# Splitting the state's normalisation by rows around the last square root, and the later summed taps into one-tap pieces on GpSimd

## What was changed

ScalarE normalises rows 0 to 3 of the first 11 images, takes the last two images' square root, then normalises rows 1 to 15 of the last two images, then rows 4 to 15 of the first 11. Before, it took 7 whole images, the root, 4 whole images, and the last two. VectorE waits for the later rows at step 4. The later sweeps' summed taps are made in twelve pieces of one tap (128x128), one behind the copy of each of steps 4 to 15, where there were three instructions of 128x512.

```diff
-COLUMNS_BEFORE_ROOT = 7
+FIRST_ROWS = 4
+PAIRS_FROM = 4
@@ gpsimd
-            def add_pairs(d):
+            def add_pairs(d, first, stop):
                 w = taps(d).rearrange("c (k o) -> c k o", o=C)
-                nc.gpsimd.tensor_tensor(w_pairs[:, d], w[:, 1::2, :], w[:, 2::2, :], ALU.add).then_inc(s_wp, 1)
+                nc.gpsimd.tensor_tensor(w_pairs[:, d, first:stop, :], w[:, 2 * first + 1:2 * stop:2, :],
+                                        w[:, 2 * first + 2:2 * stop + 1:2, :], ALU.add).then_inc(s_wp, stop - first)
...
-                    add_pairs(0)
+                    add_pairs(0, 0, PAIRS)
...
             for step in range(1, 3 * STEPS):
                 d, j = divmod(step - 1, STEPS)
-                if step == SIDE - 4:
-                    pool.wait_ge(s_w2, 16)
-                if SIDE - 4 <= step < SIDE - 1:
-                    add_pairs(step - (SIDE - 4) + 1)
                 k = number(step)
                 pool.wait_ge(s_even, k)
                 nc.gpsimd.tensor_copy(evens(line(d, place(d, j + 1))), by_position(before[:, k % 2, 0, :])
                                       ).then_inc(s_kept, 1)
+                if PAIRS_FROM <= step < PAIRS_FROM + 3 * PAIRS:
+                    if step == PAIRS_FROM:
+                        pool.wait_ge(s_w2, 16)
+                    later, i = divmod(step - PAIRS_FROM, PAIRS)
+                    add_pairs(1 + later, i, i + 1)
@@ scalar
             act.wait_ge(s_norm, Y_TABLE + 1)
-            for i in range(COLUMNS_BEFORE_ROOT):
-                normalise(i, slice(0, SIDE))
+            for i in range(FULL):
+                normalise(i, slice(0, FIRST_ROWS))
             square_root(Y_TABLE + 1, Y_TABLES[1])
-            for i in range(COLUMNS_BEFORE_ROOT, FULL):
-                normalise(i, slice(0, SIDE))
             act.wait_ge(s_norm, Y_TABLE + 2)
             for i in range(FULL, OWN):
                 normalise(i, slice(1, SIDE))
+            for i in range(FULL):
+                normalise(i, slice(FIRST_ROWS, SIDE))
@@ vector
                 if step == 1:
                     dve.wait_ge(s_cols, OWN)
+                elif step == FIRST_ROWS:
+                    dve.wait_ge(s_cols, OWN + FULL)
@@ tensor
-                            pe.wait_ge(s_wp, d + 1)
+                            pe.wait_ge(s_wp, PAIRS * (d + 1))
```

## What the kernel has to compute

```python
x = x + attention(_gn(x), w_in, b_in, w_out, b_out)      # every image attends to 3 or 4 neighbours
x = x + sweeps(_gn(x), w_down, w_up, w_right, w_left)

def _propagate(x, w, axis, reverse):                     # one sweep; K = 9 taps, PAD = 4
    xm = jnp.moveaxis(x, axis, 0)
    if reverse: xm = xm[::-1]
    def step(prev, cur):
        new = cur + relu(_conv1d(prev, w))
        return (new, new)
    _, outs = jax.lax.scan(step, xm[0], xm[1:])          # 15 steps, each on the line before
    ...
# sweeps: down, up (axis 2), right, left (axis 3)
```

## Where the time went without the edit

| of the profiled execution | before |
|---|---|
| its own time | 426.53 us |
| span of the slowest core (core 3) | 424.7 us (cores: 416.1 to 424.7) |
| PE / DVE / ACT / POOL busy | 92% / 70% / 35% / 46% |
| L862 DVE, odd positions of a line | x59, mean 310 ns |
| L474 POOL, addition of 128x1024 in the attention | x26, mean 2376 ns |
| `w_later`, the later sweeps' taps (L522) | 1728 KB, 7.9 us from issue to landing, issued at 260.25 |

### Its profile

How to read it: one execution, slowest core, us unless ns; L and a number is a source line. 1 busy time by engine, 2 the same in 40 slices (tenths; PEclk the granted TensorE clock), 3 DMA queues, 4 the chain that set the end, 5 groups by cost and what they waited for, 6 DMA issues and landing times.

```text
span 424.7 us, 12880 instructions; the slowest of 8 cores (416.1 to 424.7 us)
## 1 busy us (share of the span) xinstructions
PE 390.8 (92%) x5418; PEld 311.1 (73%) x5418; DVE 299.4 (70%) x856; ACT 148.9 (35%) x302; POOL 193.3 (46%) x160
## 2 busy tenths in 40 slices
PE   8956859999999999999999996999899989999997
PEld 4644736777777777777677552898799989998996
DVE  3965644878978968878897646466766666766665
ACT  1850334574576676566465676100000000000000
POOL 8300062885888988959869240012311111113432
PEclk9995797999999999999999999899999999999999
DMA  7799892440440430331100002100000000000112
GB/s 191 210 238 197 228 241 67 125 123 6 124 121 8 125 100 2 101 101 48 55 0 2 3 2 104 66 3 2 3 4 2 3 3 4 3 3 2 43 44 82
DMA packets 16122, 29.64 MB, mean 70 GB/s; under 512 B 2064, under 2 KB 11488, under 8 KB 15936
## 3 DMA queue, kind: packets, MB, share of 16 engines
q1 hardware_dynamic: 15648, 28.71, 24.8%
q10 hardware_dynamic: 416, 0.11, 0.1%
HBM read 18.35 MB, written 10.35 MB: 68 GB/s over the span
## 4 chain that ended last, share of the span: by engine, by line
PE 75%; DVE 10%; DMA 7%; ACT 3%; issue 3%; SPq 1%; ACTq 0%; DVEq 0%
PE ps_t L1065 13%; PE ps_t L962 11%; PE ps_m L1065 11%; PE ps_o L982 11%; PE ps_o L1065 9%; PE ps_m L889 9%; DMA parts_of_k_and_q<-parts 4%; DVE row_max L722 4%; PE ps_o L914 3%; PE ps_o L996 2%; DMA kstack<-parts_of_k_and_q 2%; ACT state L650 1%; DMA cst<-small_dram 1%; ACT probs L606 1%; PE ps_m L962 1%
## 5 line engine op out<-in xcount | busy, mean ns | idle before, releaser
L722 DVE TENSOR_REDUCE row_max<-ps_m 128x1 f32<-128x512 f32 x208 | 122.3, 634 | 49.7 <-PE ps_m L889 49.6
L606 ACT ACTIVATE probs<-ps_t 128x512 f32<-128x512 f32 x177 | 96.7, 596 | 59.9 <-PE ps_t L962 56.6
L474 POOL TENSOR_TENSOR sums<-probs 128x1024 f32<-128x1024 f32 x26 | 61.8, 2376 | 80.9 <-ACT probs L606 80.9
L889 PE MATMUL ps_m<-kstack,qstack 96*128 96x256 f32 x384 | 85.0, 307 | 9.7 <-DMA kstack<-parts_of_k_and_q 8.0
L474 POOL TENSOR_TENSOR sums<-sums,probs 128x1024 f32<-128x1024 f32 x36 | 85.5, 2375 | 9.2 <-ACT probs L606 5.0
L962 PE MATMUL ps_t<-qstack,kstack 98*128 98x256 f32 x354 | 80.1, 309 | 6.4 <-issue 4.9
L962 PEld LDWEIGHTS ps_t<-qstack,kstack 98*128 98x128 f32 x354 | 55.1, 192 | 26.6 <-issue 18.4
L889 PEld LDWEIGHTS ps_m<-kstack,qstack 96*128 96x128 f32 x384 | 63.4, 200 | 14.8 <-issue 9.2
L565 POOL COPY state<-before 128x104 f32<-128x104 f32 x44 | 12.1, 274 | 112.9 <-DVE before L853 112.9
L982 PE MATMUL ps_o<-probs,v 128*32 128x256 f32 x768 | 52.6, 391 | 0.0
L1065 PE MATMUL ps_o<-before,w_pairs 128*64 128x91 f32 x960 | 48.3, 243 | 0.0
(11 more groups left out here) (131 smaller groups left out, 436.8 us busy)
## 6 DMA issues: line engine op xcount, KB each, us to landing
parts_of_k_and_q<-parts SPq DMA_DIRECT2D x33, 256.0 KB, 3.7
kstack<-parts_of_k_and_q SPq DMA_DIRECT2D x20, 256.0 KB, 4.1
qstack<-parts_of_k_and_q SPq DMA_DIRECT2D x13, 256.0 KB, 3.9
kstack<-parts_of_k_and_q SPq DMA_DIRECT2D x20, 128.0 KB, 4.9
x_all<-x_dram SPq DMA_DIRECT2D x4, 512.0 KB, 8.2
w_later<-sweep_dram SPq DMA_DIRECT2D x1, 1728.0 KB, 7.9
qstack<-parts_of_k_and_q SPq DMA_DIRECT2D x13, 128.0 KB, 2.9
out_dram<-out_cols SPq DMA_DIRECT2D x3, 416.0 KB, 2.4
```

Of the source, the lines that this page charges most:

```text
L474: engine.tensor_tensor(sums[:, place, :], first, probs[:, tile % P_RING, :], ALU.add).then_inc(s_add[adder], 1)
L606: nc.scalar.activation(probs[:, n % P_RING, 512 * half:512 * half + 512], score_bank(2 * n + half)[0][:, :], ACT.Exp, scale=SCALE).then_in ...
L722: vec.tensor_reduce(row_max[:, p % 2, w, half:half + 1], ps_m[m % M_RING][:, 0:n * L], AX.X, ALU.max).then_inc(s_mr, 1)
L889: last = mm(ps_m[m % M_RING][:, L * k:L * k + L], qstack[0:PARTS, p % Q_RING, h, 128 * qt:128 * qt + 128], kstack[0:PARTS, PLACE[j], h, :] ...
```

## Forecast, written ahead of the run

The bound was taken as a chain: TensorE waiting for the last two images' table and ScalarE's copies, then full in the sweeps, where VectorE's last update delays steps. 2.1 + 0.8 + 2.5 - 0.6 = 4.8 us gave 423.3 us, range 421.6 to 425.2.

## Timing with the edit

Change in run time: -1.4%.

423.06 us median (422.40 to 432.37, 4 runs), beside 428.75 us for the kernel before (427.46 to 429.44, 4 runs): ratio 0.9858, 95% interval 0.9823 to 0.9894, so 1.4% faster. The profiled execution took 422.4 us; its slowest core is core 6.

What follows compares the result with a forecast made beforehand.

Steps and rivals of the forecast that it cites:

- TensorE's earlier start: Between attention and first sweep: square root 1.2 us earlier, TensorE's 1.0 us wait behind four images gone; together 2.1 us.
- full clock in the first step: First step of the sweeps, run at granted clock 0.55, may keep the full clock: 1.3 us, counted as 0.8.
- long holds of VectorE ended: Sweeps: GpSimd's 1.26 us additions no longer hold VectorE's last update; 0.83 us in each of three steps, 2.5 us.
- given back by the twelve pieces: Sweeps: one-tap additions allowed 0.05 us of delay in each of twelve steps, 0.6 us lost.
- The rival, the transfer of the later taps: First step: this transfer, not idle time, lowers the clock; filling idle would leave five of eight cores at 3.9 us.
- The strongest way to the other side: Sweeps: every piece holds VectorE's last update for its whole 0.43 us, 5.2 us in twelve steps, ending at 428.7 us.

## Afterwards

### Why the prediction was right

**The main cause.** The kernel is 1.4% faster (ratio 0.9858, 0.9823 to 0.9894) because three losses of TensorE's time, of similar size, were cut. Three additions of 128x512 on GpSimd, which each held VectorE's last update of a step for 1.10 us instead of 0.27 us, became twelve of 128x128 that hold it for 0.30 us: 2.2 us, shown by a kernel with that part alone, in which the stretch from GpSimd's copy of step 1 to that of step 44 fell from 111.4 to 109.2 us. TensorE starts the first step 2.70 us after the variance of the last two images ("the last variance" below) instead of 4.10 us: 1.4 us. And the first step keeps the full clock, 2.43 us instead of 3.8 to 3.9 us: 1.4 us on the cores that had lost it. Both of the latter appear in full in a kernel with the split by rows alone, in which the sweeps' stretch was 111.3 us.

**The sum.** 423.3 us were forecast and 423.06 us measured, by 4.8 us of gain in four terms. In the trace they are:

| term | forecast | trace |
|---|---|---|
| TensorE's earlier start | 2.1 us | 1.4 us |
| full clock in the first step | 0.8 us | 1.4 us on five of eight cores, the slowest among them |
| long holds of VectorE ended | 2.5 us | 2.5 us |
| given back by the twelve pieces | 0.6 us | 0.4 us (0.03 us in each) |
| sum | 4.8 us | 4.9 us |

So the total is right partly by luck: two misses, 0.7 us too much and 0.6 us too little, cancel. From the last variance to the end, the slowest core took 162.5 us before (424.7 - 262.18) and 157.1 us after (420.6 - 263.47), 5.4 us less. The 0.5 us beyond the table was not forecast: two steps of the sweeps, the 9th and the 47th, were 0.36 and 0.35 us longer before than after, and two others, the 22nd and the 34th, are 0.09 and 0.16 us longer after, some 0.45 us in all (last section).

**The term that was too large.** Eleven normalisations of four rows were put at about 0.2 us each, done before the last variance is ready, so that the square root would start at once and TensorE 1.2 us earlier; with 1.0 us for TensorE's wait behind four whole images the term was taken as 2.1 us. The eleven took 3.81 us, 0.33 us from one to the next ((3.81 - 0.48) / 10), so the root still waited 0.84 us where 1.36 us had been, a gain of 0.5 us and not 1.2 us. The step that failed was to scale the instruction's time with its elements: 64 elements take 484 ns, 192 take 685 ns and 256 took 788 ns, which puts the part that does not depend on the elements at 0.38 us. The other half of this term was sized well: TensorE's wait behind four whole images fell by 0.86 us (1.01 to 0.15), against the 1.0 us forecast.

The Trainium skill, page "ScalarE: Activation LUTs", section "Rules for kernel authors", budgets about 0.3 us per ACTIVATE and 0.83 ns per element; an estimate by that page is 0.35 us for 64 elements. The measured 0.33 us from one to the next agrees; for 256 elements it would give 0.51 us and the trace had 0.60 us, as an element more cost 1.4 ns here ((0.597 - 0.333) us / 192). The elements of an image are written 52 bytes apart; whether that is why was not tested.

**The term that was too small.** The forecast had 1.3 us for a first step at the full clock and counted 0.8 us of it, as the clock only might be kept; it also let the idle stretch in front of that step shrink to 0.4 us, and 1.07 us were left. In the kernel before, TensorE stood idle for 2.48 us in front of the first step on every core; five of eight then took 3.77 to 3.87 us for it, three took 2.43 to 2.44 us. With 1.07 us of idle time all eight took 2.43 to 2.44 us, at a granted clock of 1.00 where the slowest core had 0.55, close to the lower of the two levels, 1.2 of 2.4 GHz. That the low clock comes with the idle time was shown by filling it: with two more unread products in the kernel before, and everything else unchanged, the idle stretch was 0.77 us and all eight cores took 2.43 to 2.44 us. The rival, the transfer of the later taps that runs at about the same time, falls twice: in the kernel after, the slowest core's first step lay wholly within that transfer (DMA share 1.01) at the full clock, and in the kernel before, core 0 had the low clock (0.57) when the transfer was all but over (DMA share 0.02).

**The holds.** The prediction let the update end 0.13 us after the addition's end, and so found that a piece of one tap costs nearly nothing, since the part of the update that is left after it fits in its normal length. With one, two and four taps the additions took 0.46, 0.73 and 1.26 us and the update 0.30, 0.57 and 1.10 us, ending 0.12, 0.13 and 0.13 us after the addition. The strongest way to the other side, each piece holding the update for its whole length, 5.2 us in all, did not come: 0.03 us a piece. VectorE's preceding instruction, which reads one operand from PSUM, kept its 0.27 us beside every addition; here the one beside the first addition of the kernel before (295.77 to 297.03):

```profile
295.76 0.27 DVE L860 TENSOR_TENSOR odd_conv<-ps_o,odd_rest 128x104 f32<-128x104 f32 x1
```

The Trainium skill, page "SBUF — State Buffer", section "Who interferes with whom", says that a VectorE instruction with two SBUF inputs contends with a GpSimd instruction that reads SBUF, and that one with at most one SBUF input, outside the 2-port perf modes, does not. The trace agrees: the held update has two SBUF inputs and took 1.10 us, the one before it has one and took 0.27 us.

**What stays open.** Why three of eight cores kept the clock with the same 2.48 us of idle time is not told by any row, so on how many cores this gain arises differs from run to run: with the taps alone, four of eight had the long first step. The whole-time ratios of the single parts (0.9921 and 0.9894) have intervals too wide to add up to tenths of a microsecond; the split above rests on the traces.

### What to carry to other kernels

An instruction that is only in the way of another engine for as long as it outlasts the start of that engine's work can be cut into pieces that end early enough in that work for it to end when it would have ended anyway: here a quarter of the columns per piece cost not a quarter of the hold but 0.03 of 0.83 us. Before an instruction is split, take its fixed part from two of its sizes in a trace: eleven pieces of a quarter of the elements cost 0.33 us each here, more than half of the 0.60 us of a whole one. And an idle stretch of TensorE in front of a dense part can cost twice: the wait itself, and the first microseconds behind it at the lower clock (here 1.4 us behind 2.48 us of idle time, on five of eight cores).

### Not expected of the hardware

One step of the first sweep took 2.86 us instead of 2.50 us on all eight cores of the kernel before, the ninth of them on each. VectorE stood there before one instruction, 0.36 us longer than in the other steps. The same happened in the 47th step of all, 2.83 us instead of 2.48 us. From the timeline of core 3:

```profile
289.91 0.27 DVE L848 TENSOR_TENSOR even_sum<-ps_m,even_conv 128x104 f32<-128x104 f32 x1 [0.94 <-PE ps_m L1065]
...
388.90 0.27 DVE L848 TENSOR_TENSOR even_sum<-ps_m,even_conv 128x104 f32<-128x104 f32 x1 [0.91 <-PE ps_m L1065]
```

The idle time given at the first is 0.94 us, 0.58 us in the steps around it, and the chain of waits calls 0.40 us of it issue, that is, time in which the engine waited for nothing that the profile shows. Both steps were as long (0.35 to 0.38 us more than their neighbours) with the one-tap pieces alone and with the filled idle stretch, and were not with the split by rows alone or in the kernel after. In these two, two other steps are longer, on cores 4 and 5 of the former and on all cores of the latter: the 22nd, 2.59 us instead of 2.50 us, and the 34th, 2.64 us instead of 2.48 us. So it goes with the split by rows, which adds one wait to VectorE's instructions, and not with the taps; what happens there was not tested.
